# Eight probability buffers, three transpose buffers, values 13 slots behind, and refitted filler in an attention and FFN layer

**Trace summary.** The page is one execution under the profiler, slowest core; times in us unless marked ns, Lnnn a source line. Parts: engine busy times, 40 slices in busy tenths (PEclk is TensorE's granted clock), DMA queues, the critical chain, the costliest instruction groups (busy, mean ns, idle before and its releaser), DMA issues.

```text
span 1833.2 us, 22148 instructions; the slowest of 8 cores (1816.4 to 1833.2 us)
## 1 busy us (share of the span) xinstructions
PE 1755.2 (96%) x8224; PEld 792.4 (43%) x8224; DVE 575.0 (31%) x992; ACT 255.3 (14%) x460; POOL 284.0 (15%) x420
## 2 busy tenths in 40 slices
PE   6998799799999999999999999999999999999995
PEld 2443344344444444444444444444444444444442
DVE  0114455554612212112113321321121221134587
ACT  0114455420411010110100000001101101000011
POOL 5004345531011111110101000010110111011000
PEclk9999899999999999999999999999999999999998
DMA  9966657778554444444527443244444446188222
GB/s 148 184 112 95 119 106 129 147 131 186 92 92 69 81 79 71 78 78 75 92 46 128 80 76 63 47 80 81 69 81 81 69 81 114 18 145 150 35 86 99
DMA packets 145063, 173.76 MB, mean 95 GB/s; under 512 B 107712, under 2 KB 109888, under 8 KB 143680
## 3 DMA queue, kind: packets, MB, share of 16 engines
q0 software_dynamic: 39424, 136.33, 43.1%
q1 hardware_dynamic: 105536, 36.03, 9.7%
HBM read 266.70 MB, written 8.39 MB: 150 GB/s over the span
## 4 chain that ended last, share of the span: by engine, by line
PE 87%; DMA 7%; POOL 2%; DVE 2%; issue 1%; ACT 1%; SPq 0%; DVEq 0%; ACTq 0%; POOLq 0%
PE ps L313 24%; PE ps L325 24%; PE ps L343 20%; DMA pT<-prb 5%; PE ps L292 4%; PE ps L366 4%; PE ps L256 2%; DMA wk<-wk_os 2%; PE ps L177 2%; PE ps L199 2%; PE ps L240 1%; PE ps L220 1%; PE ps L273 1%; POOL prb L648 1%; PE ps L185 1%
## 5 line engine op out<-in xcount | busy, mean ns | idle before, releaser
L313 PE MATMUL ps<-y1T,wgu 128*128 128x512 bf16 x2048 | 464.6, 380 | 2.2 <-DMA y1T<-y1b 2.2
L325 PE MATMUL ps<-y1T,wgu 128*128 128x512 bf16 x2048 | 462.9, 379 | 0.0
L313 PEld LDWEIGHTS ps<-y1T,wgu 128*128 128x128 bf16 x2048 | 200.7, 98 | 245.3 <-issue 4.9
L325 PEld LDWEIGHTS ps<-y1T,wgu 128*128 128x128 bf16 x2048 | 200.4, 98 | 241.6
L611 ACT ACTIVATE sil<-ps,gus 128x512 f32<-128x512 f32 x128 | 88.1, 689 | 1006.3 <-PE ps L313 777.3
L343 PE MATMUL ps<-wd,h_lo 128*128 128x512 bf16 x1024 | 222.3, 379 | 0.0
L483 DVE SCALAR_TENSOR_TENSOR h_hi<-ps,gus,sil 128x512 bf16<-128x512 f32 x64 | 48.1, 751 | 355.6 <-PE ps L325 355.6
L483 DVE SCALAR_TENSOR_TENSOR h_lo<-ps,gus,sil 128x512 bf16<-128x512 f32 x64 | 48.1, 751 | 343.7 <-PE ps L325 342.9
L343 PEld LDWEIGHTS ps<-wd,h_lo 128*128 128x128 bf16 x1024 | 100.1, 98 | 120.9
L343 PE MATMUL ps<-wd,h_hi 128*128 128x512 bf16 x640 | 139.4, 379 | 0.0
L412 DVE TENSOR_REDUCE mins<-ps 128x1 f32<-128x640 f32 x128 | 105.3, 823 | 91.3 <-PE ps L227 91.1
(11 more groups left out here) (91 smaller groups left out, 1050.0 us busy)
## 6 DMA issues: line engine op xcount, KB each, us to landing
wgu<-wg_is POOLq DMA_DIRECT2D x64, 512.0 KB, 6.7
wgu<-wu_is POOLq DMA_DIRECT2D x64, 512.0 KB, 5.1
wd<-wd_bs POOLq DMA_DIRECT2D x52, 512.0 KB, 5.2
wq<-wq_os POOLq DMA_DIRECT2D x16, 512.0 KB, 36.2
wo<-wo_bs POOLq DMA_DIRECT2D x8, 1024.0 KB, 12.4
Sx<-x_res POOLq DMA_DIRECT2D x32, 256.0 KB, 4.5
y<-Sx SPq DMA_DIRECT2D x16, 512.0 KB, 3.7
wdf<-wd_bs POOLq DMA_DIRECT2D x12, 512.0 KB, 8.1
```

What stands on the lines that cost most here:

```text
L313: mm = t.matmul(bank(2 * (u % 4)), wgu[(2 * i) % 5][:, 128 * k:128 * k + 128], y1T[:, T * k + 512 * tt:T * k + 512 * tt + 512], start=(k = ...
L325: mm = t.matmul(bank(2 * (u % 4) + 1), wgu[(2 * i + 1) % 5][:, 128 * k:128 * k + 128], y1T[:, T * k + 512 * tt:T * k + 512 * tt + 512], st ...
```

**Timings so far.**

| what | value |
|---|---|
| median of 3 runs | 1833.48 us (1833.37 to 1835.39) |
| profiled execution, its own time | 1835.03 us |
| its span, slowest core | 1833.2 us (the cores: 1816.4 to 1833.2) |
| TensorE busy | 1755.2 us, 96% |
| VectorE, GpSimd, ScalarE busy | 31%, 15%, 14% |
| attention: first to last transpose issued | 138.1 to 391.3 us |
| stretch 260 to 320 us: TensorE busy, granted clock | 57.17 of 60 us, 1.00 |

**Computes.**

```python
# x: (2, 4096, 2048) float32; 16 query heads, 4 key/value heads of 128, window 512
q = (x @ Wq).reshape(B, S, 16, 128).transpose(0, 2, 1, 3)
k, v = ...                      # 4 heads each, repeated 4 times
scores = q @ k.T / 128          # sliding window: key in (query - 512, query]
probs = softmax(where(valid, scores, neg))
attn = (probs @ v) @ Wo
x = layernorm(x + attn)
g, u = x @ Wg.T, x @ Wu.T       # 8192 wide; integer weights minus 128, times a scale
x = layernorm(x + (silu(g) * u) @ Wd.T)
```

**Change tried.** The probability buffers go from four to eight and the transpose buffers from two to three; the small buffers of minima, sums and reciprocals go to eight. Room is made by storing five masks, as those of query tiles 4 to 7 are the same, and by borrowing the place of `dsc`, which is therefore loaded after attention. The values follow 13 slots behind instead of nine. Mask products of query tiles 1 and 2 get narrower (384 and 256 columns for 512). The output projection's first quarter is spread anew: slots 96 to 101 take the heads already finished of tiles 0 and 1, and the last part of each tile, which needs the last heads, comes at slot 110 + 4j. In the last slot 12 products of the second quarter stand ahead of the last part. `wo` loads come in four pieces instead of two.

```diff
+NPR = 8
+LAG = 13
-    prb = [at(f"prb{i}", 640, BF16, 146 * KB + 1280 * i if i < 3 else 192 * KB + 11904) for i in range(4)]
-    pT = [at(f"pT{i}", 5 * 512, BF16, (150 + 5 * i) * KB) for i in range(2)]
+    msk = at("msk", 5 * 640, BF16, 136 * KB)
+    prb_off = [136 * KB + 6400 + 1280 * i for i in range(6)] + [192 * KB + 512 + 5120 + 1280 * i for i in range(2)]
+    prb = [at(f"prb{i}", 640, BF16, prb_off[i]) for i in range(NPR)]
+    pT_off = [150 * KB, 155 * KB, 192 * KB + 512]
+    pT = [at(f"pT{i}", 5 * 512, BF16, pT_off[i]) for i in range(3)]
...
+        wo_at = {96 + 3 * j + q: (j, q) for j in range(2) for q in range(3)}
+        for j in range(NQT):
+            wo_at[110 + 4 * j] = (j, 3)
+            if j >= 2:
+                wo_at.update({104 + 4 * j: (j, 0), 105 + 4 * j: (j, 1), 107 + 4 * j: (j, 2)})
...
-            for n in range(NIT + 12):
+            for n in range(NIT + 11):
...
-                    if qt < 3:
-                        t.matmul(sc[:, 0:512], idn[:, :], msk[:, mk:mk + 512], start=False, stop=True)
-                    else:
-                        t.matmul(sc[:, 0:128], idn[:, :], msk[:, mk:mk + 128], start=False, stop=True)
+                    mw = 128 * max(4 - qt, 1)
+                    t.matmul(sc[:, 0:mw], idn[:, :], msk[:, mk:mk + mw], start=False, stop=True)
...
-                if n >= 9 and n % 4 == 1 and n - 9 < NIT:
-                    m = (n - 9) // 4
+                if n >= LAG and n % 4 == LAG % 4 and n - LAG < NIT:
+                    m = (n - LAG) // 4
...
-                if n >= 108:
-                    j = (n - 108) // 4
+                if n in wo_at:
+                    j, part = wo_at[n]
...
+                    if n == NIT + 10:
+                        t.wait_ge(ld_wo[1], 64)
+                        t.wait_ge(ac_exp, NIT)
+                        for h in range(12):
+                            t.matmul(bank(0), attn[:, T * h:T * h + 128], wo[1][:, 512 * h:512 * h + 512],
+                                     start=(h == 0), stop=False)
+                    if part == 3:
+                        t.wait_ge(ve_pv, 25 + j)
...
-                if n >= 4:
-                    s.wait_ge(ld_pt[(n - 4) % 8], 16 * ((n - 4) // 8 + 1))
-                s.activation(prb[n % 4][:, :], ps[n % 2][:, 0:640], AF.Exp, bias=mins[n % 4][:, :],
+                if n >= NPR:
+                    s.wait_ge(ld_pt[n % 8], 16 * (n // 8))
+                s.activation(prb[n % NPR][:, :], ps[n % 2][:, 0:640], AF.Exp, bias=mins[n % 8][:, :],
...
-                if m >= 2:
-                    sy.wait_ge(pe_pv, m - 1)
-                out = pT[m % 2][:, :].rearrange("p (b h q) -> p b h q", b=5, h=4)
+                if m >= 3:
+                    sy.wait_ge(pe_pv, m - 2)
+                out = pT[m % 3][:, :].rearrange("p (b h q) -> p b h q", b=5, h=4)
...
+            sy.wait_ge(pe_pv, 32)
+            for i in range(8):
+                sy.wait_ge(ld_pt[i], 256)
             sy.dma_start(gus[:, :], gu_scl[:, :]).then_inc(ld_scl, 16)
             sy.dma_start(dsc[:, :], d_scl[:, :]).then_inc(ld_scl, 16)
```

More of the change, by code:

```diff
@@ L38, in build_nc @@
     x_res = nc.dram_tensor("x_res", [NQT, 128, D], F32, kind="ExternalInput")
-    masks = nc.dram_tensor("masks", [128, NQT * 640], BF16, kind="ExternalInput")
+    masks = nc.dram_tensor("masks", [128, 5 * 640], BF16, kind="ExternalInput")
     wq_os = nc.dram_tensor("wq_os", [HQ, 128, 2048], F32, kind="ExternalInput")
@@ L64, in build_nc @@
     wq = [at(f"wq{i}", 2048, BF16, wq_off[i] * KB) for i in range(12)]
-    msk = at("msk", NQT * 640, BF16, 136 * KB)
-    prb = [at(f"prb{i}", 640, BF16, 146 * KB + 1280 * i if i < 3 else 192 * KB + 11904) for i in range(4)]
-    pT = [at(f"pT{i}", 5 * 512, BF16, (150 + 5 * i) * KB) for i in range(2)]
+    msk = at("msk", 5 * 640, BF16, 136 * KB)
[3 more added lines that the diff above has]
+    pT = [at(f"pT{i}", 5 * 512, BF16, pT_off[i]) for i in range(3)]
     attn = at("attn", HQ * T, BF16, 160 * KB)
@@ L87, in build_nc @@
     idn = at("idn", 128, BF16, o + 8704)
-    mins = [at(f"mins{i}", 1, F32, o + 9728 + 32 * i) for i in range(4)]
-    sums = [at(f"sums{i}", 1, F32, o + 9856 + 32 * i) for i in range(4)]
-    rec = [at(f"rec{i}", 1, F32, o + 9984 + 32 * i) for i in range(4)]
+    mins = [at(f"mins{i}", 1, F32, o + 8960 + 32 * i) for i in range(8)]
+    sums = [at(f"sums{i}", 1, F32, o + 9216 + 32 * i) for i in range(8)]
+    rec = [at(f"rec{i}", 1, F32, o + 9472 + 32 * i) for i in range(8)]
     bst = [at(f"bst{i}", 24, F32, o + 10112 + 96 * i) for i in range(8)]
@@ L217, in _ @@
                     kb = TK * g + 128 * qt
-                    mk = 640 * qt
+                    mk = 640 * min(qt, 4)
                     sc = ps[n % 2]
                     t.matmul(sc[:, 0:512], ql, kT[:, kb:kb + 512], start=True, stop=False)
-                    if qt < 3:
-                        t.matmul(sc[:, 0:512], idn[:, :], msk[:, mk:mk + 512], start=False, stop=True)
-                    else:
-                        t.matmul(sc[:, 0:128], idn[:, :], msk[:, mk:mk + 128], start=False, stop=True)
+                    mw = 128 * max(4 - qt, 1)
+                    t.matmul(sc[:, 0:mw], idn[:, :], msk[:, mk:mk + mw], start=False, stop=True)
                     t.matmul(sc[:, 512:640], ql, kT[:, kb + 512:kb + 640], start=True, stop=False)
@@ L240, in _ @@
                         mm = t.matmul(bank(6 + m % 2), vT[:, 512 * (qt + b) + 128 * g:512 * (qt + b) + 128 * g + 128],
-                                      pT[m % 2][:, 512 * b:512 * b + 512], start=(b == 0), stop=(b == 4))
+                                      pT[m % 3][:, 512 * b:512 * b + 512], start=(b == 0), stop=(b == 4))
                     mm.then_inc(pe_pv, 1)
@@ L260, in _ @@
                         mm.then_inc(pe_q, 1)
-                if n >= 108:
-                    j = (n - 108) // 4
-                    if n == 108:
+                if n in wo_at:
+                    j, part = wo_at[n]
+                    if n == 96:
                         t.wait_ge(ld_wo[0], 32)
-                    if n % 4 == 0:
-                        t.wait_ge(ve_pv, 25 + j)
+                    if part == 0:
                         if j < 2:
@@ L271, in _ @@
                             t.wait_ge(ve_wo, j - 1)
-                    for h in range(4 * (n % 4), 4 * (n % 4) + 4):
+                    if n == NIT + 10:
[6 more added lines that the diff above has]
+                        t.wait_ge(ve_pv, 25 + j)
+                    for h in range(4 * part, 4 * part + 4):
                         mm = t.matmul(bank(4 + j % 2), attn[:, T * h + 128 * j:T * h + 128 * j + 128],
                                       wo[0][:, 512 * h:512 * h + 512], start=(h == 0), stop=(h == HQ - 1))
-                    if n % 4 == 3:
+                    if part == 3:
                         mm.then_inc(pe_wo, 1)
             for b in range(1, 4):
-                t.wait_ge(ld_wo[b % 2], 32 * (b // 2 + 1))
+                t.wait_ge(ld_wo[b % 2], (64, 96, 128)[b - 1])
                 for j in range(NQT):
@@ L290, in _ @@
                         t.wait_ge(ve_wo, 8 * (b - 1) + j + 1)
-                    for h in range(HQ):
+                    for h in range(12 if (b, j) == (1, 0) else 0, HQ):
                         mm = t.matmul(bank(j), attn[:, T * h + 128 * j:T * h + 128 * j + 128],
@@ L408, in _ @@
                                 ALU.mult).then_inc(ve_p, 1)
-            for n in range(NIT + 13):
+            for n in range(NIT + 12):
                 if n < NIT:
                     v.wait_ge(pe_sc, n + 1)
-                    v.tensor_reduce(mins[n % 4][:, :], ps[n % 2][:, 0:640], AX.X, ALU.min).then_inc(ve_min, 1)
+                    v.tensor_reduce(mins[n % 8][:, :], ps[n % 2][:, 0:640], AX.X, ALU.min).then_inc(ve_min, 1)
                 if 1 <= n < NIT + 1:
@@ L415, in _ @@
                     v.wait_ge(ac_exp, m + 1)
-                    v.reciprocal(rec[m % 4][:, :], sums[m % 4][:, :]).then_inc(ve_rec, 1)
-                if n >= 10 and n % 4 == 2 and n - 10 < NIT:
-                    m = (n - 10) // 4
+                    v.reciprocal(rec[m % 8][:, :], sums[m % 8][:, :]).then_inc(ve_rec, 1)
+                if n > LAG and n % 4 == (LAG + 1) % 4 and n - LAG - 1 < NIT:
+                    m = (n - LAG - 1) // 4
                     g, qt = m // 8, m % 8
@@ L423, in _ @@
                                   bank(6 + m % 2).rearrange("p (h q) -> p h q", h=4)).then_inc(ve_pv, 1)
-                if n >= 112 and n % 4 == 0:
-                    j = (n - 112) // 4
+                if n >= 111 and n % 4 == 3:
+                    j = (n - 111) // 4
                     v.wait_ge(ld_xr[0][j], 16)
@@ L585, in _ @@
                 s.wait_ge(ve_min, n + 1)
-                if n >= 4:
-                    s.wait_ge(ld_pt[(n - 4) % 8], 16 * ((n - 4) // 8 + 1))
-                s.activation(prb[n % 4][:, :], ps[n % 2][:, 0:640], AF.Exp, bias=mins[n % 4][:, :],
```

(34 more changed lines are left out.)

**Outcome.** The kernel now needs 1.9% less time.

The changed kernel takes 1798.96 us (median; undisturbed runs 1797.62 to 1800.35), against 1833.48 us: a ratio of 0.9813, 95% interval 0.9801 to 0.9826, so 34.5 us faster. The profiled execution took 1800.35 us, with a span of 1798.6 us on its slowest core. One run at 1908.81 us, in which four cores had a lower clock than the others, is left out of the ratio.

A forecast was written before the change was run, and what follows sets the result against it. TensorE's path was taken to set the end, with the DMA engines limiting the gain. Gaps 27, clock 11, and masks with filler 3 sum to 41 us off 1833 us; predicted 1791 us, range 1774 to 1808.

The forecast's parts named there:

- The gaps: In attention, 138 to 395 us: 27 of the 34.6 us that TensorE waits for the exponential were to go.
- The clock: In attention's three stretches with long gaps, granted 0.87, 0.89 and 0.94: 11 of 15 us were to go.
- The DMA limit: Last 80 us of attention: 39 transposes at 1.15 us each plus loads, 59 us of transfers, limit the gain.
- The way to a slower kernel: Attention's transposes bound by DMA throughput, more buffers only lengthen the queue, loads delayed: about 1840 us; chance of slower 0.03.
- Later values and the third transpose buffer: In attention, values thirteen slots behind and a third transpose buffer keep the other end from waiting; no size given.
- The filler at the tail and the narrower masks: In attention, narrower masks and the filler at the tail were to give 3 us.

**Why the forecast held, and which step of it did not.**

**The main cause is the number of probability buffers.** An exponential could not overwrite its buffer before that buffer's transpose had landed. With four buffers ScalarE waited 54.2 us for this between 160 and 400 us, and TensorE 34.6 us for ScalarE; in the changed kernel it is 8.3 and 5.3 us. With four buffers and the rest of the change kept, the waits were 55.5 and 31.6 us and the kernel took 1838.2 us; with eight buffers alone it took 1808.3 us, against 1833.5 us before and 1799.0 us for the whole change. Only four and eight were run, so how many buffers are needed is open.

**The gaps: right for the wait that was named.** Forecast was that 27 of the 34.6 us that TensorE waited for the exponential go. 29 went. TensorE's idle time as a whole fell by less, from 39.3 to about 20.8 us between the first exponential and the last, because new waits came at the output projection's filler (below).

**The clock: right, and worth more than was counted.** Forecast was that 11 of 15 us go. Before, 160 to 200, 200 to 260 and 320 to 380 us had granted clocks of 0.87, 0.89 and 0.94. After, the only stretch in attention below full is 300 to 320 us, 0.83: 20 x 0.17 = 3.4 us left, so some 12 of those 15 us went. The forecast left out the start and the end of attention. Over all slots, an estimate from the granted clocks (0.93 and 0.91 before, 0.95 in the last group after) is 195.4 x 0.07 + 58.4 x 0.09 = 19 us lost before and 62.7 x 0.05 = 3 us after, so 16 us went. In a stretch below full the clock changes between two levels, 1.2 and 2.4 GHz: in the changed kernel it was granted at 1.00, the upper one, from 303 to 305 us, where TensorE was busy 0.93 of 2 us, and at 0.50, the lower one, from 306 to 308 us. In every stretch listed in this document where it fell TensorE had had gaps; not every gap lowered it (320 to 360 us: 10 us of gaps at 1.00). The low stretches returned with the gaps when the buffers went back to four (0.91 in both stretches from 160 to 260 us).

**The DMA limit: no obstacle, as far as the first groups show, and misread.** The transfers were named as a reason to expect less: 59 us of them in the last 80 us of attention, with 1.15 us of all sixteen engines for one transpose. The forecast took nothing off for it (1833 less 41 is 1792, and 1791 was forecast); only its range left room. The 1.15 us were worked out from 56.0%, the share of a whole queue, which also carried two loads of scale factors, `dsc` and `gus`, after the last transpose (3.3 us of the sixteen engines in the changed kernel); without them one transpose cost 1.06 us. Between 200 and 260 us of the changed kernel the DMA engines show a share of 0.93, and TensorE runs with hardly a gap beside it. The way to a slower kernel, more buffers that only lengthen the queue, did not come about: the median transpose did go from 3.2 to 3.8 us to landing, but there were eight slots to cover it (1.6 us each, 158.1 us over 96 slots; the forecast had 1.5 us).

**Later values and the third transpose buffer: right in the first three groups, and worth a term of their own.** They were said to keep the other end from waiting, without a number. With eight buffers but the lag and the transpose buffers of before, TensorE waited 12.7 us at the values for transposes, where the changed kernel shows none, and the first three groups took 177.3 us against 158.1 us. The whole kernel took 1808.5 us, only 8 to 10 us more than with both (by the ratios to the kernel before, or by the times), because the last group lost 9 us by them. With four probability buffers and the rest of the change, the first three groups were only 3 us shorter than before: the first wait hid the second.

**The filler at the tail and the narrower masks: wrong, in sign.** They were forecast to give 3 us. Instead the filler brought 12.4 us of new waits of TensorE (8.7 us for VectorE's copy of the values' product, 3.7 us for a PSUM bank), and the last group, slot 96 to 127, went from 58.4 to 62.7 us although its wait for ScalarE had shrunk from 11.7 to 5.0 us. Roughly, 29 us of old gaps and 16 us of clock less these 12 us make 33 of the 34.5 us that the kernel gained. So the forecast came within 8 us of the time because errors partly cancelled: gaps and clock gave 7 us more than forecast, this term some 15 us less. The cause is the new place of each tile's last part: it needs the heads that were finished last, and it stands one slot behind the matmul that makes them. The later values forced a new place, as the values' product of tile j now comes at slot 109 + 4j and the old filler needed it at 108 + 4j. The timeline of TensorE around one such slot in the changed kernel (start us, us, engine, line; idle time before in brackets):

```profile
338.93 1.24 PE L251 MATMUL ps<-pT,vT 128*128 128x512 bf16 x5
340.00 1.03 PE L292 MATMUL ps<-wo,attn 128*128 128x512 bf16 x4
340.87 0.38 PE L233 MATMUL ps<-kT,qT 128*128 128x512 bf16 x1
...
341.20 0.22 PE L238 MATMUL ps<-msk,idn 128*128 128x128 bf16 x1
343.15 1.02 PE L292 MATMUL ps<-wo,attn 128*128 128x512 bf16 x4 [1.74 <-DVE attn L441]
```

VectorE's timeline in the same stretch:

```profile
341.52 0.82 DVE L431 TENSOR_REDUCE mins<-ps 128x1 f32<-128x640 f32 x1 [1.43 <-PE ps L238]
342.26 0.15 DVE L435 RECIPROCAL rec<-sums 128x1 f32<-128x1 f32 x1
342.33 0.67 DVE L441 CAST attn<-ps 128x512 bf16<-128x512 f32 x1
```

The values' product was done at 340.2 us and VectorE was idle for 1.43 us just before 341.52. But in its program the copy (line 441) stands behind the minimum of the next slot (line 431), and that waits for the next scores. So the copy starts at 342.33, and the part that needs it at 343.15. With the copy put ahead of that minimum, VectorE's timeline at the same place of the tile reads:

```profile
329.22 0.82 DVE L431 TENSOR_REDUCE mins<-ps 128x1 f32<-128x640 f32 x1 [0.85 <-PE ps L238]
329.96 0.15 DVE L435 RECIPROCAL rec<-sums 128x1 f32<-128x1 f32 x1
330.30 0.69 DVE L441 CAST attn<-ps 128x512 bf16<-128x512 f32 x1 [0.18 <-PE ps L251]
331.54 0.82 DVE L431 TENSOR_REDUCE mins<-ps 128x1 f32<-128x640 f32 x1 [0.56 <-PE ps L238]
```

and on TensorE the last part (line 292) follows the scores without a gap (the same kernel, the same tile):

```profile
331.22 0.22 PE L238 MATMUL ps<-msk,idn 128*128 128x128 bf16 x1
331.27 1.03 PE L292 MATMUL ps<-wo,attn 128*128 128x512 bf16 x4
```

That single move took the kernel to 1786.6 us, 12.4 us below the whole change, the copy's wait from 8.7 to 0.4 us, and the last group to 51.0 us. So the step that failed is the filler's term: it counted where filler was added and not what the filler would have to wait for.

What is left in the last group is open as to its parts: nine slots without filler still stand in it, and TensorE waited 4.9 us for ScalarE and 3.0 us for a PSUM bank even with the copy moved. The masks' own share was not measured: new filler and narrower masks together, at a lag of nine with two transpose buffers, showed no gain (1808.5 us with them, 1808.3 us without).

The Trainium skill, "Perfetto Trace Analysis", section "Optimization Strategy", says that a gap that keeps returning on the engine that should be full can mean that there is not room enough for the next tile, by the number of buffers or the size of tiles. The trace agrees: between 160 and 400 us TensorE's wait for ScalarE came 21 times before and 6 times after, as ScalarE's wait for a buffer went from 25 times to 4. The copy's wait also kept returning in the last group (five waits of up to 1.7 us in the profile), but more buffers were not what it lacked: another place in VectorE's program removed it.

**What to carry to other kernels.**

When an engine waits for a buffer, count the loop around that buffer in slots, and expect the next shorter loop to show itself once it is fixed: here eight probability buffers alone gave 25 to 27 us, and later values with a third transpose buffer, which with four probability buffers shortened the first three groups by 3 us at most, another 8 to 10. When filler is placed by data that another engine has to copy out, look at where that copy stands in the other engine's program: one slot too late cost 12.4 us, and VectorE was idle just before. A busy share says little of this; TensorE's read 96% before and after a change of 34.5 us.

**What the runs showed of the hardware that was not expected.**

Transposes kept pace at a DMA share that looked like the limit. From 220 to 250 us the changed kernel's DMA engines show a share of 1.00, and TensorE was busy 29.32 of 30 us at full clock beside it:

```profile
220.00:250.00 30.00, 29.32 (x165) 13.81 (x167) 17.98 (x40) 17.29 (x39) 15.18 (x20) 1.00 1.00 152
```

That share has no ceiling at 1.00. With VectorE's copy moved one slot earlier, 300 to 320 us read 1.10:

```profile
300.00:320.00 20.00, 15.25 (x82) 7.34 (x85) 14.10 (x31) 11.25 (x26) 13.53 (x19) 0.91 1.10 201
```

So a share near 1.00 did not mean that the stage was bound by its transfers.

Nor is the price of a transpose, as its share of the sixteen engines, a fixed number. From 200 to 260 us, with no other load on its queue, the kernel before (first two lines) had 27 transposes at 39.3% of 60 us, or 0.87 us each; the changed kernel had 40 at 68.2%, or 1.02 us each:

```profile
q1 hardware_dynamic: 18144, 4.43, 39.3%
pT<-prb SPq DMA_TRANSPOSE x27, 2.6
q1 hardware_dynamic: 26246, 6.40, 68.2%
pT<-prb SPq DMA_TRANSPOSE x40, 3.9
```

The 1.15 us of the forecast came from 320 to 400 us of the kernel before, where the queue also carried the loads of `dsc` and `gus`. From 360 to 400 us of the changed kernel these two are all that it carried:

```profile
q1 hardware_dynamic: 288, 1.11, 8.2%
```

That is 3.3 us of 40 us. Without it the 39 transposes cost (44.8 - 3.3) / 39 = 1.06 us each, close to the 1.04 us over the changed kernel's attention (55.6% of 240 us over 128).
